# A recommender tower on one core: job 13's last layers behind the last products, lots in two banks, and a tenth table in unit seven

## The diff under test

Unit seven (index 6) looks up ten tables on TensorE, so tiles 12 and 13 gather 16 rows each, not 17. In step 15 only the four pieces of layer one of job 13 are left, in two banks by turns; its other three pieces run in step 16 behind the last products, ahead of job 14. The odd lots of tile 15 are transposed into a second bank, so that a lot waits for the copy of the one but last. The two dense parts and the two turns in the middle of step 15 are gone, the dense parts run later, and the turns at the end are two, not four.

```diff
-PER_UNIT = [9, 10, 10, 10, 10, 10, 9, 9]
+PER_UNIT = [9, 10, 10, 10, 10, 10, 10, 9]
-ROWS_TURNS, PAIRS_TURNS = 2, 4
+PAIRS_TURNS = 2
-for _p, _m in enumerate([1, 1, 2, 2, 3, 3, 4]):
+for _p, _m in enumerate([2, 3, 3, 3]):
     PIECE_AT.setdefault((TILES - 1, _m), []).append((TILES - 3, _p))
-for _p in range(PIECES):
-    PIECE_AT.setdefault((TILES, SLOTS - 1), []).append((TILES - 2, _p))
+PIECE_AT[TILES, SLOTS - 1] = [(TILES - 3, _p) for _p in range(L1, PIECES)] + [(TILES - 2, _p) for _p in range(PIECES)]
 # bank_of
+            if job == TILES - 3 and p % 2:
+                return chosen_ps[0]
             return product[0] if job == TILES - 2 and p % 2 else layer_ps
+        def turned_bank(T, n):
+            return chosen_ps[1][:, :].rearrange("p (f s) -> p f s", f=4) if T == TILES - 1 and n % 2 else turned
 # copy_lot (ScalarE)
-                               turned[:, 0:k, :].rearrange("p f (i q) -> p i q f", i=QUAD))\
+                               turned_bank(T, n)[:, 0:k, :].rearrange("p f (i q) -> p i q f", i=QUAD))\
 # transpose_lot (TensorE)
-                    pe.wait_ge(lots_out, L)
+                    pe.wait_ge(lots_out, L - 1 if T == TILES - 1 and n > 0 else L)
-                    last = nc.tensor.transpose(turned[:, k, :], ...
+                    last = nc.tensor.transpose(turned_bank(T, n)[:, k, :], ...
 # layer (TensorE)
-                    pe.wait_ge(layer_out, j - 1 if job == TILES - 2 and p > 0 else j)
+                    pe.wait_ge(layer_out, j - 1 if job >= TILES - 3 and p > 0 else j)
 # the steps (TensorE)
-                    if s == TILES - 1 and m == 4:
-                        for p in range(2):
-                            dense_part(TILES - 1, p)
-                        keep_warm(TILES - 2, ROWS_TURNS)
 ...
-            for p in range(2, L1):
+            for p in range(L1):
                 dense_part(TILES - 1, p)
```

More of the change, by code:

```diff
@@ L609, in transpose_lot @@
                 if L >= 1:
-                    pe.wait_ge(lots_out, L)
+                    pe.wait_ge(lots_out, L - 1 if T == TILES - 1 and n > 0 else L)
                 for k, f in enumerate(lot):
-                    last = nc.tensor.transpose(turned[:, k, :], rows[:, (FIRST_ROW[T] + f - 1) % ROWS_RING, :],
+                    last = nc.tensor.transpose(turned_bank(T, n)[:, k, :], rows[:, (FIRST_ROW[T] + f - 1) % ROWS_RING, :],
                                                ident[:, :])
```

## What the kernel has to compute

```python
e = jnp.stack([tbl_0[ids[:, 0]], ..., tbl_25[ids[:, 25]]], axis=1)
sd = jnp.einsum('bfd,bd->bf', e, dense)
ss = jnp.einsum('bfd,bgd->bfg', e, e)
z = jnp.concatenate([dense, sd, ss[:, iu, ju]], axis=1)   # iu, ju: upper triangle
h = jnp.concatenate([z, dense], axis=1)
h = jnp.maximum(h @ W_top1 + b_top1, 0.0)                 # 607 -> 512
h = jnp.maximum(h @ W_top2 + b_top2, 0.0)                 # 512 -> 256
y = h @ W_top3                                            # 256 -> 1
```

## Baseline

| | |
|---|---|
| device time of the profiled execution | 362.34 us |
| its span in the trace | 360.5 us |
| PE busy | 343.7 us (95%), 4402 instructions |
| POOL busy | 249.8 us (69%), 262 gathers, 3.1 us each from issue to landing |
| DVE busy / ACT busy | 239.3 us (66%) / 153.3 us (43%) |
| chain that ended last | PE 82%, DMA 7%, DVE 6% |
| granted TensorE clock | 1.00 |

### One profiled run, no edit

One profiled execution on the slowest core, in us unless ns is written; L12 is line 12 of the kernel. 1 busy time (PEld: TensorE's weight loads), 2 busy tenths in 40 slices (PEclk: granted clock), 3 DMA queues, 4 the chain that ended last, 5 costly groups with the idle time before them and its releaser, 6 DMA issues.

```text
span 360.5 us, 10693 instructions
## 1 busy us (share of the span) xinstructions
PE 343.7 (95%) x4402; PEld 333.7 (93%) x4402; DVE 239.3 (66%) x746; ACT 153.3 (43%) x224; POOL 249.8 (69%) x269
## 2 busy tenths in 40 slices
PE   6699899999999999999999899999999999998796
PEld 5598789999999999999999899999999999997695
DVE  4799998667847686866857478566857666742132
ACT  1356856253363635344353543436353543342200
POOL 6777777777777777777777777777777777775000
DMA  5997976647435563556435654356535464424020
GB/s 188 298 264 236 256 160 141 120 98 137 106 89 124 125 133 102 111 106 142 107 101 113 133 120 111 90 119 134 120 96 107 123 122 104 98 66 94 20 45 18
DMA packets 76523, 44.87 MB, mean 124 GB/s; under 512 B 53261, under 2 KB 70397, under 8 KB 76476
## 3 DMA queue, kind: packets, MB, share of 16 engines
q1 hardware_dynamic: 66446, 26.73, 32.8%
q0 software_dynamic: 8384, 17.19, 19.3%
q10 hardware_dynamic: 1646, 0.29, 0.5%
HBM read 38.41 MB, written 5.76 MB: 123 GB/s over the span
## 4 chain that ended last, share of the span: by engine, by line
PE 82%; DMA 7%; DVE 6%; SPq 1%; issue 1%; ACT 1%; ACTq 0%
PE chosen_ps L599 18%; PE chosen_ps L601 18%; PE product L629 14%; PE layer_ps L643 10%; PE turned L612 8%; PE layer_ps L676 7%; PE layer_ps L637 4%; DMA gram<-in_tbl 3%; DVE onehot L412 3%; DMA eT<-in_tbl 2%; DVE table_lo L418 2%; PE layer_ps L681 1%; DMA gram_dram<-gram 1%; DMA pairs<-gram_dram 1%; SPq L281 1%
## 5 line engine op out<-in xcount | busy, mean ns | idle before, releaser
L391 POOL DMA_INDIRECT rows<-in_tbl,ids x262 | 249.0, 950 | 80.7 <-issue 76.5
L412 DVE TENSOR_SCALAR onehot<-ids_spread,row_of 128x256 fp32r<-128x256 int32 x616 | 193.2, 381 | 5.7 <-DMA ids_spread<-in_ids_rows 4.3
L599 PE MATMUL chosen_ps<-onehot,table_hi 128*128 128x256 f32 x576 | 151.5, 298 | 1.8 <-issue 1.6
L601 PE MATMUL chosen_ps<-onehot,table_lo 128*128 128x256 f32 x576 | 142.2, 282 | 0.0
L599 PEld LDWEIGHTS chosen_ps<-onehot,table_hi 128*128 128x128 f32 x576 | 109.1, 189 | 3.3 <-issue 2.2
L601 PEld LDWEIGHTS chosen_ps<-onehot,table_lo 128*128 128x128 f32 x576 | 109.7, 190 | 0.0
L508 ACT COPY eT<-chosen_ps 128x256 f32<-128x256 f32 x77 | 49.3, 640 | 77.0 <-PE chosen_ps L601 72.8
L496 ACT COPY eT<-turned 128x512 f32<-128x512 f32 (+1 forms) x70 | 46.8, 668 | 71.7 <-PE turned L612 66.6
L527 ACT COPY gram<-product 118x416 f32<-118x416 f32 x58 | 47.9, 931 | 22.6 <-PE product L629 22.5
L629 PEld LDWEIGHTS product<-eT 128*54 128x54 f32 x2048 | 52.7, 130 | 3.8 <-issue 1.3
L629 PE MATMUL product<-eT 128*54 128x52 f32 x2048 | 55.0, 214 | 1.3 <-issue 0.8
(11 more groups left out here) (42 smaller groups left out, 119.3 us busy)
## 6 DMA issues: line engine op xcount, KB each, us to landing
ids_spread<-in_ids_rows SPq DMA_DIRECT2D x77, 128.0 KB
gram_dram<-gram SPq DMA_DIRECT2D x62, 87.8 KB
rows<-in_tbl,ids POOLq DMA_INDIRECT x262, 3.1
eT<-in_tbl SPq DMA_DIRECT2D x6, 512.0 KB, 9.0
pairs<-gram_dram SPq DMA_DIRECT2D x31, 58.5 KB
gram<-in_tbl SPq DMA_DIRECT2D x3, 512.0 KB, 8.9
xT<-in_xT SPq DMA_DIRECT2D x8, 128.0 KB
w1p<-in_W_top SPq DMA_DIRECT2D x1, 702.0 KB
```

The source lines that it names most:

```text
L391: nc.gpsimd.indirect_dma_start(out=rows[:, at % ROWS_RING, :], out_offset=None, in_=tables[TABLE_OF[f]], in_offset=bass.IndirectOffsetOnAx ...
L412: made = nc.vector.tensor_scalar(onehot[:, at % PARTS_RING, j, :], ids_spread[:, i % IDS_RING, :], row_of[:, c:c + 1], None, ALU.is_equal)
L599: nc.tensor.matmul(chosen_ps[i % 2][:, 0:UNIT], table_hi[:, k, c, :], hot, start=(c == 0), stop=False)
L601: last = nc.tensor.matmul(chosen_ps[i % 2][:, 0:UNIT], table_lo[:, k, c, :], hot, start=False, stop=(c == CELLS - 1))
```

## Measured

The kernel now needs 1.1% less time.

The changed kernel takes 358.75 us (median of 4 runs, 358.12 to 359.81), the kernel before 363.20 us in the same runs: a ratio of 0.9893, 95% interval 0.9872 to 0.9915. The profiled execution took 358.12 us, its span is 356.3 us, 4.2 us less than before.

The account below looks back on a forecast made before the run. It took TensorE's order of work, not the gathers, to bound the stretch between tile 14's and tile 15's products. Its terms, -7.7 + 1.65 + 1.7 = -4.35 us, gave 359.0 us, between 357.4 and 361.0 us.

Parts of the forecast that it names:

- That the stretch was bound by TensorE's order of work, not by the gathers: Tile 14's products' end to tile 15's start: 14.9 us on TensorE, seven layer pieces in one bank each waiting for VectorE.
- 7.7 us off the stretch, priced as pieces of 0.92 us in two banks: Between tile 14's and tile 15's products: 7.2 us of work remains, four pieces at 0.92 us included, so 7.7 us go.
- 1.65 us for the tenth table: Where TensorE is always busy: 16 more products at 0.12 us, less two one-row lots, add 1.65 us.
- 1.7 us given back behind the last products, as the layers outlast the data: Start of last products to pair values: TensorE's work takes 14.8 us, the data took 13.1 us before, so +1.7 us.
- The gathers' margin of 1.5 us: Before tile 15's products: last gather starts at 327.9 us, its row lands at 331.0, about 1.5 us before TensorE asks.
- The way to a slower end, the clock at half: At the last products: clock falls to half, some 10 us take twice as long, near 368 us; chance of slower 0.02.

## Looking back

### Why the prediction was right

**The main cause.** The kernel became faster, 358.75 instead of 363.20 us, because TensorE no longer waits for VectorE and ScalarE to read out a bank of PSUM before it writes the next layer piece (a part of the three layers of an earlier tile) or the next lot of transposed rows into it, ahead of the last tile's products. With both second banks taken back and all the rest of the change kept, the kernel took 362.57 us, as long as the kernel before beside it (362.64 us, ratio 0.9999, 0.9978 to 1.0019), and a lower clock was not the reason: the six of its ten executions with a mean granted clock of 1.000 took 361.54 to 362.65 us. So the rest of the change, taken together and without these banks, gains nothing. It did shorten the stretch from the end of tile 14's products to the start of tile 15's, which fell from 14.88 to 6.94 us in the whole change and was 9.89 us without the second banks, but the tenth table and the longer way behind the last products cost as much again.

With only the layer pieces back in one bank the kernel took 360.75 us (ratio 0.9955 against 0.9893), with only the lots back 359.54 us (0.9921): about 2.3 us for the one bank and 1.0 us for the other, and the second figure is within the noise, though TensorE's waits for ScalarE came back in its trace and the stretch grew by 1.4 us. All this was shown by taking banks out of the changed kernel. The banks alone in the kernel before were not tried, nor was taking only the dense parts (the share of the last tile's layer one that needs no pair products) and the turns (products of no use) out of the stretch.

The Trainium skill, "PSUM — Partial Sum Buffer", section "Summary: rules for kernel authors", has for reading PSUM while a matmul runs: target a different bank. The traces agree that this pays: in one bank, where TensorE waits until VectorE has read it, a layer piece came every 1.60 us, in two banks every 0.89 us.

**That the stretch was bound by TensorE's order of work, not by the gathers: right.** With the tenth table, and so two gathers fewer, as the only change to the kernel before, the stretch stayed at 14.88 us and the time rose to 363.82 us.

**7.7 us off the stretch, priced as pieces of 0.92 us in two banks: right.** It lost 7.94 us. By the rows of the two chains, 3.81 us of that are the three pieces that left the stretch, with 0.87 us of pauses between them, and 1.42 us the dense parts and turns that left it; the other 2.71 us came off the pieces and lots that stayed, which need no longer wait. The prediction made one term of this and did not say which part would last. The runs did: with the three pieces left in the stretch, in two banks, the kernel took 358.89 us (ratio 0.9899 against 0.9893). The stretch was then 2.71 us longer (9.65 us), but what follows it 2.15 us shorter. In two banks moving the pieces is nearly a transfer.

**1.65 us for the tenth table: right in kind, a little low.** The two steps in which TensorE looks up that unit's tables took 41.18 instead of 39.37 us, 1.81 us more.

**1.7 us given back behind the last products, as the layers outlast the data: right.** From the start of the last products to the last tile's pair products it took 14.82 us, against 13.13 before and 14.8 predicted, and TensorE did not pause for data there.

**The gathers' margin of 1.5 us: the step that was mis-sized.** Two gathers fewer were to bring the last one from 330.37 to 327.9 us; it began at 329.26 us. GpSimd's first gather was 0.11 us later, and the mean spacing was (329.26 - 2.87) / 259 = 1.260 us instead of (330.37 - 2.76) / 261 = 1.255 us, which over 259 gathers is 1.3 us. With 2.8 us to landing the row was there at 332.1 us, 0.6 us ahead of TensorE's load at 332.68 us. It still sufficed, but with luck in it: in the six traces with 260 gathers the last one began between 1.89 and 3.96 us behind the end of tile 14's products. In the changed kernel's own it was 2.21 us; in two of the six it was over 2.8 us, from where on the row comes too late for a load like that of the changed kernel. Without the table the gathers did not suffice: the changed kernel with nine tables took 360.08 us (ratio 0.9921) and waited 1.96 us for rows. So the table, which costs 1.8 us, pays for itself here, because the stretch is now short enough for the gathers to end it; that it gains about 1.0 us more is within the noise.

**The way to a slower end, the clock at half: it did not come.** The granted clock was 1.00 in every stretch from 326 to 354 us. Where a variant did meet it, it lasted for part of the way only: with nine tables the last tile's products took 5.61 instead of 3.41 us. The 10 us put on it would have been far too many there.

### What to carry to other kernels

Where TensorE waits between pieces for another engine to read its bank, look for a bank that is idle in that stretch: two banks in turn took 0.7 us off each piece here. Moving three other pieces behind the last products changed the time by no more than the noise, as TensorE's work there then outlasted the data that it had waited for before. Before shortening a stretch, work out when every other supply of it arrives: the gathers, with no part in the long stretch, would have ended the short one. Leave such a supply more room than it varies by: over 260 gathers a difference of 0.005 us in the mean spacing is over 1 us, more than the 0.6 us that were left.

### What the runs showed of the hardware

Behind a wait of 2 us the clock was lower. In the changed kernel with nine tables TensorE waited 1.96 us for gathered rows and was busy for 0.73 of the 2.6 us from 330.0 to 332.6 us. Its windows (PE busy, PEld, DVE, ACT, POOL, granted clock, DMA share, GB/s):

```profile
330.00:332.60 2.60, 0.73 (x7) 0.54 (x5) 0.57 (x2) 0.00 (x0) 1.23 (x2) 1.00 0.63 121
332.60:334.80 2.20, 1.30 (x5) 0.90 (x5) 0.00 (x0) 0.94 (x2) 0.00 (x0) 0.54 0.06 18
334.80:339.00 4.20, 4.19 (x90) 4.19 (x92) 0.84 (x1) 0.89 (x1) 0.00 (x0) 0.50 0.14 37
```

At 0.50 it is the lower of the two levels, 1.2 GHz, and the products took 5.61 us instead of 3.41. The Trainium skill, "TensorE: Matmul & The Clock Gate", section "HAM oscillation — how this bites in real kernels", tells of waits for a DMA between stretches of products that put the clock back to half; this run agrees in kind, with the rows just shown, after a shorter wait (1.96 us) than those of that section.

Behind a row of short waits it fell as well. In the changed kernel without second banks (same columns):

```profile
340.00:344.00 4.00, 2.89 (x22) 2.42 (x20) 1.74 (x4) 0.18 (x1) 0.00 (x0) 1.00 0.27 44
344.00:347.00 3.00, 2.97 (x14) 2.98 (x15) 0.35 (x1) 0.00 (x0) 0.00 (x0) 0.54 0.48 64
```

Two layer pieces began 1.71 us apart there (344.03 and 345.73 us in its timeline) instead of 0.89. The kernel before was busy for less, 3.23 of 5 us from 335 to 340 us, and kept its clock at 1.00 in the profiled execution. Which pauses cost the clock was not settled.
